# A decoder layer's cross-attention: inverse deviation by a power on GpSimd, sums over probabilities three chunks at a time, other slots for keys and values

### What is the reference?

```python
q_in = layernorm(decoder_hidden)
kv_in = layernorm(encoder_output)            # 1500 x 128 for each sample
q, k, v = q_in @ Wq.T, kv_in @ Wk.T, kv_in @ Wv.T        # 16 heads of 8
q, k = rope(q), rope(k)
scores = q @ k.T * SCALE + temporal_bias
attended = softmax(scores) @ v
...
```

### What does the change do?

The inverse deviation is now computed on GpSimd alone, in five steps with one power, and ScalarE's logarithm and exponential for it are gone. Sums over the probabilities are made in slots 0, 3, 6 and 9, for three chunks each, with six buffers of probabilities in place of four. Keys are projected in slots 1, 5, 8 (before 0, 4, 8), values in slots 2, 4, 6 (before 1, 2, 3), keys are rounded in slots 5, 8, 11 (before 3, 7, 11), the maxima of a sample begin in slot 6 (before 5), and the statistics stand in slots 5, 6, 7, 9, 10, 11 (before 3, 5, 6, 7, 9, 10). The turned half of the keys has one buffer for all three thirds.

```diff
-def guess(act, at, n):
-
-    act.wait_ge(at["var_made"], VAR_STEPS * (n + 1))
-    positive(act, at["rstd_made"], RSTD_STEPS * n)
-    act.activation(at["guess"][:], at["square"][:], ACT.Ln, scale=1.0 / D).then_inc(at["guess_made"], 1)
-    act.wait_ge(at["guess_made"], 2 * n + 1)
-    act.activation(at["guess"][:], at["guess"][:], ACT.Exp, scale=-0.5).then_inc(at["guess_made"], 1)
-
-
 def inverse_deviation(pool, at, n):
-    y, v, a, mean, rstd, shift = (at[m][:] for m in ("guess", "square", "newton", "mean", "rstd", "shift"))
-    low, one_half, minus = (at["whole"][:, m, :] for m in range(3))
-    pool.wait_ge(at["guess_made"], 2 * (n + 1))
-    steps = ((a, y, y, ALU.mult), (a, a, v, ALU.mult), (a, a, low, ALU.mult), (a, a, one_half, ALU.add),
-             (rstd, y, a, ALU.mult), (mean, at["stats"][:, :, 1], at["stats"][:, :, 4], ALU.add),
-             (mean, mean, minus, ALU.mult), (shift, mean, rstd, ALU.mult))
+    scaled, v, mean, rstd, shift = (at[m][:] for m in ("scaled", "square", "mean", "rstd", "shift"))
+    share, minus_half = (at["whole"][:, m, :] for m in range(2))
+    pool.wait_ge(at["var_made"], VAR_STEPS * (n + 1))
+    steps = ((scaled, v, share, ALU.mult), (rstd, scaled, minus_half, ALU.pow),
+             (mean, at["stats"][:, :, 1], at["stats"][:, :, 4], ALU.add),
+             (mean, mean, minus_half, ALU.mult), (shift, mean, rstd, ALU.mult))
...
-        kt = k.sb("b_kt", [128, NB, 2, KB])
+        kt = k.sb("b_kt", [128, NB, KB])
+        kturned = k.sb("b_kturned", [128, KB])
...
-        prob = k.sb("b_prob", [CH, 4, HQ])
+        prob = k.sb("b_prob", [CH, 6, HQ])
...
-        UNIT_AT = 5
+        UNIT_AT = 6
...
+        KEYS_AT, VALUES_AT, ROUND_AT = (1, 5, 8), (2, 4, 6), (5, 8, 11)
...
-                    if c == 8 and live(i, p + 1):
+                    if c == 9 and live(i, p + 1):
...
-                    positive(pe, v_out, NB * seq(i, n))
+                    positive(pe, v_out, NB * (seq(i, n) - 1) + 2)
...
-                if r:
+                if r == 1:
                     pe.wait_ge(v_out, NB * seq(i, n) + r)
                 elif not isinstance(i, int) or n + 1 < B:
-                    pe.wait_ge(k_crossed, NB * (seq(i, n) + 1) + 1)
+                    pe.wait_ge(k_crossed, NB * (seq(i, n) + 1) + (2 if r else 1))
+                elif r:
+                    pe.wait_ge(v_out, NB * seq(i, n) + r)
...
-                    if c in (0, 4, 8) and live(i, p + 2):
-                        keys(i, p + 2, c // 4)
-                    if 1 <= c <= 3 and live(i, p + 1):
-                        vals(i, p + 1, c - 1)
+                    if c in KEYS_AT and live(i, p + 2):
+                        keys(i, p + 2, KEYS_AT.index(c))
+                    if c in VALUES_AT and live(i, p + 1):
+                        vals(i, p + 1, VALUES_AT.index(c))
                     if c >= 9 and live(i, p + 3):
                         turn(i, p + 3, c - 9)
-                    if c == 6 and live(i, p + 1):
+                    if c == 7 and live(i, p + 1):
                         pe.wait_ge(g_max, seq(i, p + 1) + 1)
-                        if live(i, p + 2):
-                            pe.wait_ge(k_crossed, NB * seq(i, p + 2) + 2)
-                        else:
-                            pe.wait_ge(v_out, NB * (seq(i, p + 1) + 1))
+                        pe.wait_ge(v_out, NB * (seq(i, p + 1) + 1))
                         pe.transpose(psum[0:NMX, BX, 0:128], mx1[:], ident).then_inc(gT_made, 1)
                     for j in js[1:]:
                         if live(i, n):
                             maxima(i, n, j)
-                    for d in (2, 1):
+                    for d in (3, 2, 1):
                         if c == 0 and live(i, p - 1):
                             values(i, p - 1, NC - d)
-                        if c and c % 2 == 0 and live(i, p):
+                        if c and c % 3 == 0 and live(i, p):
                             values(i, p, c - d)
             periods(pe, period)
-            values(0, B - 1, NC - 2)
-            values(0, B - 1, NC - 1)
+            for d in (3, 2, 1):
+                values(0, B - 1, NC - d)
...
-                        positive(act, pv_made, NC * seq(i, p) + c - 3)
-                        act.activation(prob[:, c % 4, :].rearrange("p (a c) -> p a c", a=2),
+                        positive(act, pv_made, NC * seq(i, p) + c - 5)
+                        act.activation(prob[:, c % 6, :].rearrange("p (a c) -> p a c", a=2),
...
-                    if c == 0 and later(i, p + 3):
-                        guess(act, start, seq(i, p + 3))
...
-                    if 1 <= c <= 3 and live(i, p + 1):
-                        r, n = c - 1, p + 1
+                    if c in VALUES_AT and live(i, p + 1):
+                        r, n = VALUES_AT.index(c), p + 1
...
-                    if c in (3, 7, 11) and live(i, p + 2):
-                        round_keys(i, p + 2, c // 4)
+                    if c in ROUND_AT and live(i, p + 2):
+                        round_keys(i, p + 2, ROUND_AT.index(c))
...
-                t, rope = kt[:, r, :, :], tab[:, :, r * KB:(r + 1) * KB]
+                rope = tab[:, :, r * KB:(r + 1) * KB]
                 dve.wait_ge(k_made, NB * seq(i, n) + r + 1)
                 positive(dve, k_split, NB * (seq(i, n) - 1) + r + 1)
-                dve.tensor_tensor(t[:, 0, :], psum[:, BX, 0:KB], rope[:, 0, :], ALU.mult).then_inc(k_rot, 1)
-                dve.stream_shuffle(mask=partner, out=t[:, 1, :], in_=psum[:, BX, 0:KB]).then_inc(k_crossed, 1)
+                positive(dve, k_sum, NB * seq(i, n) + r)
+                dve.tensor_tensor(kt[:, r, :], psum[:, BX, 0:KB], rope[:, 0, :], ALU.mult).then_inc(k_rot, 1)
+                dve.stream_shuffle(mask=partner, out=kturned[:], in_=psum[:, BX, 0:KB]).then_inc(k_crossed, 1)
...
-            STATS_AT = (3, 5, 6, 7, 9, 10)
+            STATS_AT = (5, 6, 7, 9, 10, 11)
```

More of the change, by code:

```diff
@@ L62 @@
 VAR_STEPS = 4
-RSTD_STEPS = 8
+RSTD_STEPS = 5
 BIAS_LEN = 128
@@ L157 @@
 CTX_GOT = 16 * NB
-CONTEXT_ARRAYS = ("stats", "apart", "square", "mean", "guess", "newton", "rstd", "shift")
-CONTEXT_SIGNALS = ("stats_made", "var_made", "guess_made", "rstd_made", "xn_made")
+CONTEXT_ARRAYS = ("stats", "apart", "square", "mean", "scaled", "rstd", "shift")
+CONTEXT_SIGNALS = ("stats_made", "var_made", "rstd_made", "xn_made")
 def variance(dve, at, n):
@@ L584, in _ @@
                     high_part(g - 3)
-                if n == 21:
-                    guess(act, start, 0)
                 if n == 23:
@@ L736, in _ @@
             pool.memset(start["vx"][:], 1.0)
-            for m, value in enumerate((-0.5 / D, 1.5, -0.5)):
+            for m, value in enumerate((1.0 / D, -0.5)):
                 pool.memset(start["whole"][:, m, :], value).then_inc(whole_made, 1)
@@ L790, in _ @@
             deviations(3)
-            pool.wait_ge(whole_made, 3)
+            pool.wait_ge(whole_made, 2)
             inverse_deviation(pool, start, 0)
@@ L962, in values @@
                                        vx[:, n % 2, c, VH * VW * g:VH * VW * g + 32],
-                                       prob[:, c % 4, OC * g:OC * (g + 1)],
+                                       prob[:, c % 6, OC * g:OC * (g + 1)],
                                        start=(c == 0 and half == 0), stop=(c == NC - 1), skip_group_check=True)
@@ L1076, in round_keys @@
                     positive(act, g_made, NU * (seq(i, n) - 1))
-                act.copy(khi[:, n % 2, r * KB:(r + 1) * KB], kt[:, r, 0, :]).then_inc(k_hi, 1)
+                act.copy(khi[:, n % 2, r * KB:(r + 1) * KB], kt[:, r, :]).then_inc(k_hi, 1)
             NORM_AT = (2, 4, 4, 5, 5, 6, 6, 7, 8, 8, 9, 10)
@@ L1158, in period @@
                             reduce(i, n, j)
-                    if c in (0, 4, 8) and live(i, p + 2):
-                        rotate(i, p + 2, c // 4)
-                    if c == 4 and live(i, p + 1):
+                    if c in KEYS_AT and live(i, p + 2):
+                        rotate(i, p + 2, KEYS_AT.index(c))
+                    if c == 5 and live(i, p + 1):
                         dve.wait_ge(g_red, NU * (seq(i, p + 1) + 1))
                         dve.tensor_reduce(mx1[:], mx[:], AX.X, ALU.max).then_inc(g_max, 1)
-                    if c == 6 and live(i, p + 1):
+                    if c == 7 and live(i, p + 1):
                         negate(i, p + 1)
@@ L1192, in add_turned @@
             def add_turned(i, n, r):
-                t = kt[:, r, :, :]
                 pool.wait_ge(k_crossed, NB * seq(i, n) + r + 1)
-                pool.tensor_tensor(t[:, 1, :], t[:, 1, :], tab[:, 1, r * KB:(r + 1) * KB], ALU.mult)\
+                pool.tensor_tensor(kturned[:], kturned[:], tab[:, 1, r * KB:(r + 1) * KB], ALU.mult)\
                     .then_inc(k_turned, 1)
                 pool.wait_ge(k_turned, NB * seq(i, n) + r + 1)
-                pool.tensor_tensor(t[:, 0, :], t[:, 0, :], t[:, 1, :], ALU.add).then_inc(k_sum, 1)
```

(5 more changed lines are left out.)

### What did one profiled run look like?

How to read it: one execution, slowest core, us unless ns; L and a number is a source line. 1 busy time by engine, 2 the same in 40 slices (tenths; PEclk the granted TensorE clock), 3 DMA queues, 4 the chain that set the end, 5 groups by cost and what they waited for, 6 DMA issues and landing times. The chain is left out here.

```text
span 1211.5 us, 32526 instructions
## 1 busy us (share of the span) xinstructions
PE 982.5 (81%) x11004; PEld 716.8 (59%) x11004; DVE 781.3 (64%) x1919; ACT 846.5 (70%) x1400; POOL 726.6 (60%) x783
## 2 busy tenths in 40 slices
PE   6975378999999999999999999999999987630480
PEld 4533146766766777676767767667776766530360
DVE  6453277777777777777777777777777650570024
ACT  5534347888888888888888888888888754220234
POOL 6531266776777776777767677777767750107250
PEclk9785568999999999999999999999999997855595
DMA  6101544666766666666666666666666562901114
GB/s 206 53 16 31 106 106 125 156 164 166 178 168 168 171 158 165 162 175 171 168 171 158 162 166 172 174 168 172 155 164 150 142 165 65 343 16 35 42 31 99
DMA packets 85961, 168.55 MB, mean 139 GB/s; under 512 B 25706, under 2 KB 49690, under 8 KB 85400
## 3 DMA queue, kind: packets, MB, share of 16 engines
q1 hardware_dynamic: 83672, 164.67, 53.5%
q0 software_dynamic: 1664, 2.31, 0.7%
q10 hardware_dynamic: 576, 0.92, 0.2%
HBM read 80.50 MB, written 13.95 MB: 78 GB/s over the span
## 5 line engine op out<-in xcount | busy, mean ns | idle before, releaser
L1128 DVE TENSOR_REDUCE b_mx<-psum 128x1 f32<-128x500 f32 x672 | 442.8, 674 | 191.1 <-PE psum L1026 184.9
L1086 ACT ACTIVATE b_prob<-psum 125x896 f32<-125x896 f32 x384 | 352.2, 918 | 102.8 <-PE psum L978 102.6
L1026 PE MATMUL psum<-b_khi,b_qmax 128*128 128x500 f32 x672 | 287.9, 447 | 20.2 <-DVE b_mx L1128 10.7
L978 PE MATMUL psum<-b_qstack,b_stack 123*125 123x224 f32 x1536 | 253.6, 288 | 6.7 <-DMA b_qstack<-bias_nodes 2.4
L978 PEld LDWEIGHTS psum<-b_qstack,b_stack 123*125 123x125 f32 x1536 | 213.7, 191 | 55.9 <-issue 37.5
L961 PEld LDWEIGHTS psum<-b_prob,cross_vx 125*32 125x32 f32 x6144 | 142.9, 111 | 91.0 <-issue 85.9
L961 PE MATMUL psum<-b_prob,cross_vx 125*32 125x112 f32 x6144 | 190.8, 265 | 1.0 <-ACT b_o L1069 0.5
L1195 POOL TENSOR_TENSOR b_kt<-b_kt,tab 128x500 f32<-128x500 f32 x96 | 120.9, 1260 | 100.8 <-DVE b_kt L1136 100.8
L209 ACT ACTIVATE xin<-xin,ctx_shift,ctx_rstd 125x128 f32<-125x128 f32 x384 | 172.9, 487 | 4.2 <-POOL ctx_shift L201 4.2
L1188 POOL TENSOR_TENSOR b_qstack<-b_qs,ct 96x896 fp32r<-96x896 f32 x96 | 159.9, 1678 | 0.0
L1026 PEld LDWEIGHTS psum<-b_khi,b_qmax 128*128 128x128 f32 x672 | 125.6, 195 | 51.7 <-DVE b_mx L1128 45.6
(11 more groups left out here) (196 smaller groups left out, 1025.7 us busy)
## 6 DMA issues: line engine op xcount, KB each, us to landing
b_stack<-b_khi SPq DMA_DIRECT2D x256, 187.5 KB, 3.0
b_qstack<-bias_nodes SPq DMA_DIRECT2D x384, 91.0 KB
xin<-ctx_in SPq DMA_DIRECT2D x96, 256.0 KB, 2.9
b_stack<-b_klo SPq DMA_DIRECT2D x128, 187.5 KB, 3.5
c_w<-w SPq DMA_DIRECT2D x2, 2048.0 KB, 12.0
o_sums<-b_o SPq DMA_DIRECT2D x16, 224.0 KB, 2.5
c_o<-o_sums SPq DMA_DIRECT2D x4, 896.0 KB, 7.9
b_qs<-xq_split SPq DMA_DIRECT2D x96, 28.0 KB, 1.9
```

What stands on the lines that cost most here:

```text
L978: mm = pe.matmul(psum[0:CH, 2 * (c % 2) + g // 2, GC * (g % 2):GC * (g % 2 + 1)], stack[0:97 + 2 * HAT, n % 2, g, c * CH:(c + 1) * CH], qs ...
L1026: pe.matmul(psum[:, BK + (seq(0, n) * NU + j) % 2, 0:KB], qmax[:, n % 2, :, :].rearrange("p h q -> p (h q)")[:, 128 * m:128 * (m + 1)], kh ...
L1086: act.activation(prob[:, c % 4, :].rearrange("p (a c) -> p a c", a=2), psum[0:CH, 2 * (c % 2):2 * (c % 2) + 2, 0:HALF], ACT.Exp).then_inc( ...
L1128: dve.tensor_reduce(mx[:, m, r:r + 1], psum[:, BK + (seq(0, n) * NU + j) % 2, 0:KB], AX.X, ALU.max)\
```

### How long did it take before?

| what | number |
|---|---|
| time, median of 3 runs | 1209.05 us (1208.65 to 1209.68) |
| the profiled execution's own time / its span | 1213.32 us / 1211.5 us |
| one sample in the loop (the scores of chunk 6 start at 600.86 and 627.27 us) | 26.4 us |
| busy between 400 and 600 us | TensorE 188.10, ScalarE 175.80, VectorE 152.72, GpSimd 146.85 us |
| one copy of projected values out of the shared bank (L1097), mean | 597 ns |
| granted TensorE clock between 400 and 1000 us | 1.00 |

### What was predicted before the run?

TensorE was taken to set the loop's time; about 1.5 us a sample gained less 0.5 us of new pause, net about 1.0 us over 31 samples, gave 1209 - 31 = 1178 us, range 1157 to 1202.

### Faster or slower?

Run time went up by 8.2%.

| what | before | after |
|---|---|---|
| median of 4 runs | 1209.37 us (1208.65 to 1215.34) | 1306.55 us (1301.49 to 1309.46) |
| ratio after / before, 95% interval | | 1.0817 (1.0765 to 1.087) |
| profiled execution / its span | 1213.32 / 1211.5 us | 1301.49 / 1299.6 us |
| one sample in the loop (mean distance of the transposes of the maxima) | 26.44 us | 30.06 us |
| first and last scores start | 188.9 and 1023.3 us | 178.8 and 1111.6 us |

The account below looks back on a forecast made before the run.

Parts of the forecast that it names:

- The pause before the second projection of the values: TensorE's longest pause in the loop, 1.13 us a sample, was to go with ScalarE's two table loads and the free slot.
- Two groups of sums fewer: Four groups of sums a sample in place of six, with fewer weight-load pauses on TensorE, were to give about 0.4 us.
- A free slot: A slot put between neighbours of the shared bank was to help remove TensorE's pause of 1.13 us a sample.
- The rounded keys were to bring 0.5 us of new pause: Before the first maxima in slot 6: ScalarE's 5 us less overlaps against TensorE's 4 us, 0.5 us a sample lost.
- The power was to take some 2.5 us: On GpSimd, 12 columns estimated at some 2.5 us, off the path since GpSimd no longer waits for the guess.
- The way named as the strongest to the slower side: GpSimd's power delays normalisation, ScalarE's exponentials wait behind, pause before maxima grows to 2 us: about 1221 us; slower 0.07.
- The factor of 31: The loop was counted as 31 samples' worth, turning a net gain of about 1.0 us a sample into some 31 us.

### Why was the prediction wrong?

It forecast 1178 us, 31 us faster; the kernel took 1306.55 us, 97 us slower.

**The main cause.** TensorE takes its work in order, and one PSUM bank is handed round between projected keys, projected values, turned context and turned maxima, each time after VectorE or ScalarE has emptied it. A sample has 12 slots, one for each chunk of scores. In the kernel before, the keys are projected in slots 0, 4 and 8, and each of these slots ends with the sums over two chunks, 0.97 us of TensorE's work that does not use the shared bank: it covers the emptying. The change projects keys in slots 1, 5 and 8 and makes the sums in slots 0, 3, 6 and 9: no slot with keys has sums any more. TensorE's pauses in the loop went from 1.13 to 5.03 us a sample and the sample from 26.44 to 30.06 us. Four hand-overs that paused nothing before make 3.0 us of them: keys to turned context 1.38, keys to values 0.82, normalised context to its turn 0.54, negated maxima to keys 0.28. The rounded keys, cast in slot 5 for slot 6, make 1.45, and the maxima of slot 1, behind a variance that runs into GpSimd's work, 0.56.

Undoing shows it. With the power, the later statistics and the new buffers kept, but slots and groups as before, the kernel took 1201.04 us; with the new slots alone added 1276.56 us; with the groups of three alone added 1246.86 us; with both 1306.55 us. So the slots are the larger part, 60 or 76 us, and the groups of three 30 or 46 us. Of the four hand-overs, putting the sums back to two chunks took the first to 0.33 us and the wait for the normalised context away, so these two belong to the groups of three. Keys to values (0.84 us) and negated maxima to keys (0.28 us) stayed: the new slots put their two users of the bank into neighbouring slots without sums between them. For keys to values this is argued and not shown by undoing, as with the old slots the same place paused 0.97 or 1.20 us, there behind the variance.

**The pause before the second projection of the values, which waits for ScalarE to empty the shared bank, was to go: 1.13 us a sample.** The pause went, its time did not come. With the power alone in the kernel before, the loop took 26.41 us a sample in place of 26.44: VectorE now came to its statistics before the context had landed (21.3 us of waiting in 400 us), and TensorE waited 1.18 us a sample for VectorE. What the power gave is 0.5% (1203.82 us, ratio 0.9951), most of it at the start, where the first scores come 8.5 us sooner. The prediction took the removal of a wait for the removal of its time and did not look for the wait behind it.

**Two groups of sums fewer were to give 0.4 us a sample.** This is the step that failed: it booked the saving and put at nothing the cover that goes with it. The saving is there: in the new slots a sample less TensorE's listed pauses is 29.0 - 3.4 = 25.6 us with groups of two (46.5 us of pauses in 13.8 samples) and 30.06 - 5.03 = 25.0 us with groups of three, 0.6 us. But the groups of three cost 30 us in the new slots and 46 us in the old ones. With the sums alone put back to two chunks in even slots, the pause before the first turn fell from 1.4 to 0.33 us.

**A free slot was to stand between neighbours of the shared bank.** This failed in the same way. It was counted in slots, not in TensorE's time: keys in slot 1 and values in slot 2 are neighbours, as keys in slot 8 and the turn in slot 9 are, and a slot without sums can be as short as 1.1 us (slot 7 of the changed kernel, 617.53 to 618.63 us). The moved slots cost 60 or 76 us, where the prediction had only 0.5 us a sample for the rounded keys.

**The rounded keys were to bring 0.5 us of new pause.** The mechanism was right and the size was not: 1.45 us. Its sum was 5 us of ScalarE, less overlaps, against 4 us of TensorE. In the changed kernel's trace, from the end of the scores of slot 4 (610.00 us), TensorE was ready for these maxima after 3.3 us (613.33 us), and could start them, behind the cast, after 4.7 us (614.71 us): TensorE's side was taken 0.7 us too long and ScalarE's 0.3 us, and half of the 1 us between them was given to overlaps. With the sums put back to two chunks the pause was 0.86 us; with the cast put ahead of the normalisations it fell to 0.63 us and the kernel to 1294.22 us.

**The power was to take some 2.5 us and stay off the path.** Right: 2.28 us, and the kernel with the power alone is not slower. The way named as the strongest to the slower side, normalisations held up by the long power and exponentials behind them, was not the way it went: in the loop of the changed kernel ScalarE stood idle 80.9 us in 400 us before exponentials, all of it for scores, and 0.0 us before normalisations. Its price of about 1221 us should by the prediction's own terms have been some 1224 us (2 us of pause against 1.5 us of gain, over 31 samples). The factor of 31 is high as well: the 98 us lost between the first and the last scores are 27 times the 3.6 us of a sample in the loop.

**The later statistics** were left out of the prediction. They keep VectorE from waiting for the context, but move the variance into GpSimd's subtraction: a step of 0.17 us took 1.25 us. With the statistics alone put back the kernel took 1287.6 us, 19 us less; half of that is the pause before the maxima of slot 1 (0.56 to 0.13 us a sample), half the wait for the rounded keys (1.45 to 1.03 us), whose fall is not explained. Beside the power alone the later statistics cost nothing (1203.82 and 1201.04 us).

**Open.** Three kernels, the one before, that with the power alone and that with power and late statistics, have their one pause in three places and of nearly one size (1.13, 1.18 and 1.20 us a sample), so that all take 26.4 us. Whether that is chance or a bound common to them was not tried. Single samples between 400 and 800 us took 26.43 to 26.45 us in the kernel before but 25.95 to 27.51 us with the power alone, which speaks against one fixed bound and does not settle it.

### What carries over to other kernels?

Before moving work between the slots of an in-order engine, list for each hand-over of a shared buffer which independent work stands between its last use and its next; grouping work can save 0.3 us a group, as here (0.6 us for two groups fewer), and uncover waits of 1 us. When an engine is freed of work, follow it to the next thing that it will wait for before the gain is booked. A pause that is the difference of two engines' times is as uncertain as both: work out each side in the changed order of its work.

### What did the runs show of the hardware?

In the traces shown here a small step of VectorE with two inputs in SBUF that began while GpSimd subtracted ended when GpSimd did. In the kernel after, VectorE's timeline has

```profile
599.81 1.25 DVE L170 TENSOR_TENSOR ctx_square<-ctx_stats 125x12 f32<-125x12 f32 x1
601.09 0.17 DVE L172 SCALAR_TENSOR_TENSOR ctx_apart<-ctx_apart 125x12 f32<-125x12 f32 x1
```

and GpSimd's

```profile
599.72 1.30 POOL L1190 TENSOR_TENSOR b_klo<-b_kt,b_khi 128x500 fp32r<-128x500 f32 x1 [1.29 <-ACT b_khi L1066]
```

The small step ends at 601.06 us, GpSimd's at 601.02 us; with the statistics put back the same step came before the subtraction and took 175 ns. The Trainium skill says in "SBUF — State Buffer", section "Who interferes with whom", that a VectorE instruction with two SBUF inputs contends with a GpSimd instruction that reads SBUF, and that the port pair they share is an exclusive lock. This trace agrees (1.25 us in place of 0.17 us).

The power on GpSimd took 1.02 us for 4 columns in the self-attention and 2.28 us for 12 here, while multiplications on GpSimd on 12 columns took 0.21 us.
